# Decoder layer on eight cores: block 1's first normalisation and query product put ahead of the first softmax tile, and the last tile and tail reordered

## What was changed

No arithmetic is added or dropped. In all three lists block 1's first normalisation, its transposes and its query product are called before block 0's first softmax tile is worked on. Block 1's gated and normed product is made between the statistics of block 0's two tiles. The absolute sum of the first weight moves from the front into the first softmax tile, so the two weight means become one product and the two thresholds one instruction, both behind the second tile; the ternary halves are spread over later places. ScalarE's cross keys of block 1 and the spread of the values are cut in halves with other work between them. At the end of the softmax the last tile's transposes and probability product come before the feed-forward, and block 1's cross output in the middle of it. In the third normalisation of block 0 the moments come before the conversion of block 1's hidden values.

```diff
...
 
 
         turn_bank, mix_bank, row_bank = banks[0], banks[1][1], banks[1][0]
-        mean_bank = [big[:, 3, 0, 0:1], row_bank[:, 0, 0:1]]
         key_bank = [banks[0][0], big[:, 1, :, :]]
 
         names = """ident_in x0_in x1_in xT0_in xT1_in qw_in kw_in xpos_in small_in v_in g_in decay_in c0_in c1_in mean_in xq_in
...
                                            [(cT_in[n][:, kc, toks], kv_raw[:, 1, kc, :]) for kc in range(KC)])
                 mm.then_inc(S["vx_ps"], 1)
 
-            def weight_means(k):
+            def weight_means():
 
                 eng.wait_ge(S["w_zero"], 1)
-                eng.wait_ge(S["w_abs"], k + 1)
-                if k == 0:
-                    tile_done(eng, "rm", 1, 1)
-                else:
-                    done(eng, "qx", 1)
-                eng.matmul(mean_bank[k], all_mean[:, :], abs_sum[:, k:k + 1], start=True, stop=True)\
+                eng.wait_ge(S["w_abs"], 2)
+                done(eng, "qx", 1)
+                eng.matmul(row_bank[:, 0, 0:2], all_mean[:, :], abs_sum[:, :], start=True, stop=True)\
                    .then_inc(S["w_abs_all"], 1)
 
             def value_spread():
 
                 landed(eng, "pick_in")
                 done(eng, "vx_sb", 0)
-                done(eng, "w_thr", 0)
+                tile_done(eng, "rm", 1, 1)
                 for s in range(2):
                     mm = eng.matmul(big[:, 3, s, :], pick[:, s, :], vx[:, :], start=True, stop=True)
                 mm.then_inc(S["vd"], 1)
...
                 done(eng, "kx_sb", n)
                 if i == 0:
                     done(eng, "kx_sb", 1)
-                    eng.wait_ge(S["vbd"], 1)
+                    eng.wait_ge(S["vbd"], 2)
                 else:
                     eng.wait_ge(S["xd"], 2 * i)
                 for c in range(KC):
...
 
                 i = TP * n + t
                 landed(eng, "ones_in")
-                eng.wait_ge(S["vbd"], 1)
+                eng.wait_ge(S["vbd"], 2)
                 if i == 0:
                     tile_done(eng, "a1", 1, 1)
                 else:
...
                 landed(eng, "wfc_in")
                 tile_done(eng, "od", n, 1)
                 if n == 0:
-                    done(eng, "w_thr", 1)
+                    done(eng, "w_thr", 0)
                 else:
                     done(eng, "x2Tl", 0)
                 out_rows(n, lambda t: row_bank[:, t, :], lambda t, kc: oT[n][:, t, kc, :], wfc_sb, "o2")
...
             variances(0)
             ret_values(1, 1)
             ctx_keys(1)
-            weight_means(0)
             variances(1)
             ret_out(0)
             value_spread()
             ret_out(1)
             x1_transposes(0)
             cross_queries(0)
+            x1_transposes(1)
             cross_scores(0, 0)
+            cross_queries(1)
             shift_transposes(0, 0, 0)
             shift_transposes(0, 0, 1)
-            x1_transposes(1)
             cross_scores(0, 1)
             shift_transposes(0, 0, 2)
             shift_transposes(0, 0, 3)
-            cross_queries(1)
             prob_values(0, 0)
             shift_transposes(0, 1, 0)
             shift_transposes(0, 1, 1)
-            weight_means(1)
+            weight_means()
             cross_scores(1, 0)
             shift_transposes(0, 1, 2)
             shift_transposes(0, 1, 3)
...
             prob_values(1, 0)
             shift_transposes(1, 1, 0)
             shift_transposes(1, 1, 1)
-            x2_transposes(0)
             shift_transposes(1, 1, 2)
             shift_transposes(1, 1, 3)
+            x2_transposes(0)
+            prob_values(1, 1)
             feed_forward(0, 0)
             feed_forward(0, 1)
-            prob_values(1, 1)
+            cross_out(1)
             feed_forward(0, 2)
             feed_forward(0, 3)
-            cross_out(1)
             hidden_out(0, 0)
             x2_transposes(1)
             hidden_out(0, 1)
...
                 done(eng, "vl", n)
                 eng.activation(y_rstd[n][:, :, :], y_rstd[n][:, :, :], ACT.Exp, scale=-0.5).then_inc(S["vr"], 1)
 
-            def cross_keys(n):
+            def cross_keys(n, half):
 
                 done(eng, "kx_ps", n)
                 done(eng, "av", n)
-                for j in range(XJ):
+                for j in (2 * half, 2 * half + 1):
                     mm = eng.activation(kx[n][:, :, :, j, :],
                                         key_bank[n].rearrange("p c (s t) -> p c s t", t=SEQ),
                                         ACT.Copy, scale=small[:, j:j + 1])
-                mm.then_inc(S["kx_sb"], 1)
+                if half == 1:
+                    mm.then_inc(S["kx_sb"], 1)
 
             def cross_values():
                 done(eng, "vx_ps", 0)
                 copy(vx[:, :], row_bank[:, 0, :]).then_inc(S["vx_sb"], 1)
 
-            def cross_values_spread():
+            def cross_values_spread(h):
 
                 done(eng, "vd", 0)
                 eng.wait_ge(S["x_zero"], 1)
-                for h in range(2):
-                    rows = slice(h * SEQ, (h + 1) * SEQ)
-                    src = big[rows, 3, :, :].rearrange("p s c -> p (s c)").rearrange("p (a d) -> p a d", d=XD)
-                    for jj in range(2):
-                        dst = vx_bd[rows, :, :, :, :, jj, (2 * jj + h) * XD:(2 * jj + h + 1) * XD]
-                        mm = copy(dst.rearrange("p s n t g d -> p (s n t g) d"), src)
+                rows = slice(h * SEQ, (h + 1) * SEQ)
+                src = big[rows, 3, :, :].rearrange("p s c -> p (s c)").rearrange("p (a d) -> p a d", d=XD)
+                for jj in range(2):
+                    dst = vx_bd[rows, :, :, :, :, jj, (2 * jj + h) * XD:(2 * jj + h + 1) * XD]
+                    mm = copy(dst.rearrange("p s n t g d -> p (s n t g) d"), src)
                 mm.then_inc(S["vbd"], 1)
 
             def cross_queries(n):
...
             gate_tanh(1)
             input_high("cT", 0)
             input_high("cT", 1)
-            weight_signs(0)
             squares(0)
             eng.preload_act_table_set("natural_log_exp_and_others")
-            cross_keys(0)
+            cross_keys(0, 0)
+            cross_keys(0, 1)
             cross_values()
-            weight_sizes(0)
+            weight_signs(0)
             head_logs(0)
             head_rstd(0)
             squares(1)
-            cross_keys(1)
+            cross_keys(1, 0)
             head_logs(1)
             head_rstd(1)
-            cross_values_spread()
+            cross_keys(1, 1)
+            cross_values_spread(0)
             norm_rstd(0, 1)
+            cross_values_spread(1)
             high_part("x1T", 0)
+            norm_rstd(1, 1)
             cross_queries(0)
-            norm_rstd(1, 1)
+            high_part("x1T", 1)
             weight_signs(1)
+            cross_queries(1)
             exponent(0, 0, 0)
             exponent(0, 0, 1)
-            high_part("x1T", 1)
+            weight_sizes(0)
             exponent(0, 0, 2)
             exponent(0, 0, 3)
             weight_sizes(1)
-            cross_queries(1)
             weight_logs(0, 0)
             weight_inverses(0, 0)
             exponent(0, 1, 0)
...
             exponent(1, 1, 0)
             exponent(1, 1, 1)
             norm_rstd(0, 2)
-            high_part("x2T", 0)
             exponent(1, 1, 2)
             exponent(1, 1, 3)
+            high_part("x2T", 0)
             eng.preload_act_table_set("gelu_and_others")
             gelu(0, 0)
             gelu_high(0)
...
                 eng.tensor_tensor(oT[n][:, t, :, :], mix_bank[:, 0, :].rearrange("p (c s) -> p c s", c=KC),
                                   oT[n][:, t, :, :], ALU.mult).then_inc(S["od"], 1)
 
-            def thresholds(k):
-                done(eng, "w_abs_all", k)
-                eng.tensor_scalar(thr[:, k:k + 1], mean_bank[k], 0.7, None, ALU.mult).then_inc(S["w_thr"], 1)
+            def thresholds():
+                done(eng, "w_abs_all", 0)
+                eng.tensor_scalar(thr[:, :], row_bank[:, 0, 0:2], 0.7, None, ALU.mult).then_inc(S["w_thr"], 1)
 
             def ternary(k, half):
 
                 raw, o = ((w1_raw, w1q), (w2_raw, w2q))[k]
                 o = o[:, :, :].rearrange("p a b -> p (a b)")
                 part = slice(half * F * D // (2 * P), (half + 1) * F * D // (2 * P))
-                done(eng, "w_thr", k)
+                eng.wait_ge(S["w_thr"], 1)
                 eng.scalar_tensor_tensor(out=o[:, part], in0=raw[:, part], scalar=thr[:, k:k + 1], in1=o[:, part],
                                          op0=ALU.is_ge, op1=ALU.mult).then_inc(S[f"w_quant{k + 1}"], 1)
 
...
             decayed(1, 1)
             normed(0)
             gated(1)
-            thresholds(0)
             norm_sum(0, 1, 0)
             norm_stats(0, 1, 0)
+            normed(1)
             norm_sum(0, 1, 1)
             norm_stats(0, 1, 1)
             norm_moments(0, 1, 0)
             norm_moments(0, 1, 1)
-            normed(1)
```

(20 more changed lines are left out.)

## What the kernel has to compute

```python
x = layernorm(x + retention(x))        # 16 heads of 16, decay mask, per-head norm, silu gate, W_O
x = layernorm(x + cross(x, ctx))       # 32 query heads of 8 on 8 key/value groups
x = layernorm(x + ffn(x))              # 256 -> 1024 -> 256, exact gelu

# cross
score = einsum('bhqd,bhkd->bhqk', qh, kh) / sqrt(8)
out = einsum('bhqk,bhkd->bhqd', softmax(score), vh) @ Wfc.T + bfc

# ffn: both weights made ternary from their own mean
mask = abs(w) >= mean(abs(w)) * 0.7
wq = sign(w) * mask
out = gelu(x @ w1q.T + b1) @ w2q.T + b2
```

## Baseline

| | us |
|---|---|
| median of 3 runs | 112.18 (110.19 to 112.28) |
| profiled execution, its own time | 111.59 |
| its span, slowest core (core 4) | 109.6 |
| spans of all cores | 105.6 to 109.6 |
| mean granted TensorE clock, by core | 0.938 to 0.981 |

### Profiler output for the unedited kernel

How to read it: one execution, slowest core, us unless ns; L and a number is a source line. 1 busy time by engine, 2 the same in 40 slices (tenths; PEclk the granted TensorE clock), 3 DMA queues, 4 the chain that set the end, 5 groups by cost and what they waited for, 6 DMA issues and landing times.

```text
span 109.6 us, 3103 instructions; the slowest of 8 cores (105.6 to 109.6 us)
## 1 busy us (share of the span) xinstructions
PE 83.5 (76%) x1316; PEld 72.6 (66%) x1316; DVE 79.0 (72%) x131; ACT 58.6 (53%) x106; POOL 30.9 (28%) x38
## 2 busy tenths in 40 slices
PE   0069979999999936645799968993799865999900
PEld 0069969998967825525399767873699754999800
DVE  3948999964914773779999499699666287469781
ACT  4242275999999983183248635507696802056000
POOL 8600380699960005040000000000009038200340
PEclk9999999999999999999558999999999998599985
DMA  0998899700089100000000000000000000000022
GB/s 21 239 233 277 249 307 326 276 24 0 6 230 318 46 6 0 0 0 0 6 0 0 6 0 6 0 6 0 0 6 0 6 0 0 0 0 0 0 96 96
DMA packets 7324, 7.63 MB, mean 70 GB/s; under 512 B 1680, under 2 KB 6416, under 8 KB 7312
## 3 DMA queue, kind: packets, MB, share of 16 engines
q1 hardware_dynamic: 7040, 7.19, 21.4%
q10 hardware_dynamic: 272, 0.26, 0.9%
HBM read 6.92 MB, written 0.52 MB: 68 GB/s over the span
## 4 chain that ended last, share of the span: by engine, by line
PE 54%; DVE 25%; issue 5%; ACT 5%; DMA 5%; POOL 2%; POOLq 1%; DVEq 0%; ACTq 0%
PE pair L290 8%; PE pair L424 6%; PE big L290 6%; PE big L455 5%; PE big L277 5%; PE pair L277 5%; DMA heads_a<-in_wqk 5%; DVE heads_a L993 4%; DVE e_max L982 4%; PE pair L471 4%; PE pair L547 3%; PE pair L490 3%; PE pair L496 2%; PE big L344 2%; PE pair L375 2%
## 5 line engine op out<-in xcount | busy, mean ns | idle before, releaser
L747 ACT ACTIVATE heads_b<-pair 128x512 f32<-128x512 f32 x16 | 8.7, 591 | 7.8 <-PE pair L471 7.8
L1179 POOL TENSOR_TENSOR w_lo<-q_par,w_hi 128x512 fp32r<-128x512 f32 x2 | 2.6, 1291 | 32.8 <-ACT w_hi L625 32.7
L471 PE MATMUL pair<-ident,heads_a 128*128 128x128 f32 x64 | 9.5, 297 | 2.7 <-issue 2.7
L982 DVE TENSOR_REDUCE e_max<-big 128x16 f32<-128x1024 f32 x8 | 9.7, 1216 | 2.2 <-PE big L455 2.1
L471 PEld LDWEIGHTS pair<-ident,heads_a 128*128 128x128 f32 x64 | 7.6, 151 | 5.2 <-issue 5.2
L993 DVE TENSOR_TENSOR heads_a<-big,e_max 128x1024 f32<-128x1024 f32 x8 | 9.8, 1224 | 0.3
L547 PE MATMUL pair<-w2q,w_lo 128*128 128x256 f32 x32 | 9.6, 326 | 0.1
L547 PE MATMUL pair<-w2q,w_hi 128*128 128x256 f32 x32 | 9.1, 313 | 0.0
L290 PE MATMUL big<-T_hi,w_hi 128*128 128x256 f32 x8 | 2.5, 410 | 6.5 <-ACT w_hi L625 6.5
L547 PEld LDWEIGHTS pair<-w2q,w_lo 128*128 128x128 f32 x32 | 7.0, 219 | 0.4 <-DVE w_lo L1034 0.3
L277 PE MATMUL big<-T_lo,w1q 128*128 128x256 f32 x32 | 6.8, 295 | 0.5 <-DVE T_lo L876 0.5
(11 more groups left out here) (152 smaller groups left out, 245.6 us busy)
## 6 DMA issues: line engine op xcount, KB each, us to landing
w_raw<-in_w SPq DMA_DIRECT2D x2, 1024.0 KB, 8.5
xT_in<-in_xt SPq DMA_DIRECT2D x2, 256.0 KB, 5.0
decay<-in_c_decay SPq DMA_DIRECT2D x1, 512.0 KB, 8.3
cT_in<-in_ct SPq DMA_DIRECT2D x2, 256.0 KB, 6.2
x_in<-in_x SPq DMA_DIRECT2D x2, 256.0 KB, 8.4
out<-x_b SPq DMA_DIRECT2D x4, 128.0 KB, 1.8
heads_a<-in_wqk ACTq DMA_DIRECT2D x1, 256.0 KB, 4.9
heads_a<-in_wqk SPq DMA_DIRECT2D x1, 256.0 KB, 5.9
```

The lines of the kernel that those rows point to most:

```text
L471: mm = eng.transpose(turn_bank[r % 2][:, q // 2, q % 2 * P:(q % 2 + 1) * P], flat[:, (4 * r + q) * P:(4 * r + q + 1) * P], ident[:, :])
L747: eng.activation(pT[i % 2][:, r, :, :, :].rearrange("p a b c -> p (a b c)"), turn_bank[r % 2].rearrange("p a b -> p (a b)"), ACT.Exp, scal ...
L982: eng.tensor_reduce(e_max[n][:, heads], score_rows(half), AX.X, ALU.max).then_inc(S["xm"], 1)
```

## Timing with the edit

The kernel now needs 5.3% less time.

| | before | after |
|---|---|---|
| median, us (range, runs) | 111.36 (110.19 to 112.28, 4) | 104.97 (104.2 to 110.53, 4) |
| ratio | | 0.947 (95%: 0.937 to 0.958) |
| profiled execution, own time | 111.59 | 104.2 |
| spans of the eight cores | 105.6 to 109.6 | 99.4 to 102.2 |
| mean granted TensorE clock, by core | 0.938 to 0.981 | 0.989 to 1.000 |

The highest time after, 110.53 us, is a disturbed run (mean clock of 0.82 to 0.83 on one die), and since the ratio leaves such runs out it is not the quotient of the two medians. The kernel is 5.3% faster, about 5.9 us.

A forecast was written before the change was run, and what follows sets the result against it. The prediction took a chain passing between engines to bound the kernel. The 6.5 us of span gained by the end of block 0's output, less 0.5 us for missed waits, gave 112.2 - 6.0 = 106.2 us, range 103.8 to 109.2.

The forecast's parts named there:

- The first maximum: First softmax maximum on VectorE, at 47.92 us before: claimed to start near 47.6 us, no later than before.
- Block 1's output product: Front: claimed to start near 39.3 instead of 40.51 us, with block 1's normalised product made between block 0's statistics steps.
- The strongest way to a slower kernel: First maximum about 2.5 us late, feed-forward's hidden work delayed, TensorE's clock no better: about 114.8 us; slower given 0.04.
- Third tile 2.7 us earlier: Softmax: third tile's maximum near 60.5 instead of 63.2 us; moved ternary halves take back about 0.4 us.
- the second score product: Softmax, TensorE: claimed to fall from 2.02 to about 1.1 us at full clock, the query product filling idle time.
- Feed-forward 1.2 us earlier: Tail: block 0 gains only about 1.2 us, as the last probability product (2.05 us) stands ahead of the feed-forward.
- the cross output 5.5: Tail: block 1's cross output claimed to start near 80 instead of 85.46 us, not waiting for the whole feed-forward.
- block 1's transposes 5.4: Tail: block 1's transposes, which left TensorE idle for 2.04 us, claimed to come near 86 instead of 91.37 us.
- the end of block 0's output 6.5: Tail: block 0's output claimed to end near 89 instead of 95.5 us.
- The output's second half: Tail: second half of block 0's output, without gap and low clock, claimed to take about 2.0 us instead of 3.31.
- What follows keeps its length: Behind the end of block 0's output: length claimed unchanged, so 6.5 us of span remain as gain.
- missed waits: Allowance in the total: 0.5 us taken off the 6.5 us gain for waits that the prediction missed.

## Looking back

### Why the prediction was right in its total, and where it missed

**The main cause.** The kernel took 104.97 us instead of 111.36 (ratio 0.947), and the profile's eight cores ended 6.8 us earlier (medians, measured from block 0's output product). Two causes make this up: the order of the work, 4.2 us, and TensorE's clock, 2.6 us. Of the order, 0.7 us are the front's, about 0.6 the early moments', and the largest part, 2.8 us, is the tail's: block 1's cross output now starts 2.4 us behind the start of block 0's feed-forward instead of 6.5 us. With the reordered last tile and tail alone in the old kernel, the kernel took 107.48 us, ratio 0.969; with the front alone 109.36 us, ratio 0.986. On TensorE the normalisation chain behind the cross output (VectorE, GpSimd, VectorE: 4.7 us in the old order) is now covered by half of the feed-forward's first products and half of the output product. TensorE's idle time ahead of block 1's second transposes fell from 2.04 to 0.25 us. The tail was tried only as one bundle. That the early cross output carries it, more than the early probability product, is read from the traces, and isn't separated by a run.

**The clock.** In the old kernel, on the core with the longest span, the granted clock was 0.50 (the level of 1.2 GHz) from 52 to 58 us, behind an idle time of 2.69 us, and 0.57 on average from 92 to 96 us, behind one of 2.04 us. In the profiled execution of the new kernel no slice of that core lies below 0.9. The Trainium skill, page "TensorE: Matmul & The Clock Gate", Part 1, describes a gate set by how busy the engine has been lately, with a halved clock as the default that "activity releases"; the traces agree with its two levels. Products that nobody reads, put into those two idle times of the old kernel (2.4 us and 1.9 us), brought 108.65 us, ratio 0.976 (0.968 to 0.984). So the clock cannot be all: 0.947 lies outside. Four of that kernel's eight cores kept the full clock throughout. They ended 69.9 us behind block 0's output product, against 72.5 for the old kernel and 65.7 for the new one. The first difference is the clock's share, the second the order's.

**The first maximum, forecast no later than before: right.** It came 0.6 us earlier (12.1 to 11.5 us behind block 0's output product, medians of eight cores). Block 1's sums, statistics and their application already stood ahead of it in the old kernel, on VectorE and ScalarE; what came in front of it was its low part (0.69 us) and, on TensorE, its transposes. Block 1's output product, which starts 1.2 us earlier as forecast, paid for that. The strongest way to a slower kernel had the first maximum wait for the whole of block 1's normalisation, 2.5 us late. There was no such wait to add.

**Third tile 2.7 us earlier, with 0.4 us given back: the size about right (2.2 us), the reason only in part.** The step to full clock was as forecast: the second score product took 1.12 us, where 1.1 had been forecast. But the prediction took the rest from work that leaves the hand-overs between tiles: VectorE's low part, a ternary half, and TensorE's query product. On the core that it read, the low part and the ternary half ahead of the second tile had not delayed that tile: VectorE still waited 0.22 us for the slow score product behind them. At full clock the old order took 13.0 us from the first to the third maximum and the new one 12.7, so leaving the hand-overs is worth 0.3 us net, and the clock 1.3 us of the 2.2. With the query product of block 1 alone put back behind the first tile, TensorE idled for 2.80 us, the clock was 0.57 from 52 to 58 us, the score product took 2.02 us again, and the third maximum came 2.4 us later. The kernel then took 106.26 us, ratio 0.957. As far as these kernels show, the product's new place gives its gain by filling the idle time, far more than by a shorter path to the first probability product.

**Feed-forward 1.2 us earlier, the cross output 5.5, block 1's transposes 5.4, the end of block 0's output 6.5: close to the medians.** Measured 1.0, 5.0 and 4.9, and 6.2 us at the end of block 1's feed-forward. The output's second half took 1.92 us (forecast: 2.0).

**"What follows keeps its length": wrong.** The distance from the end of block 1's feed-forward to the end of the span fell from 9.7 to 9.1 us (medians of eight cores). The prediction had the diff's move of block 0's moments (the step from the statistics of its third normalisation to mean and variance) before it and gave it nothing. VectorE works in order: with late moments GpSimd's power (the inverse root of the variance) ends late, the apply step idles 0.61 us for it, and block 1's sum queues behind. With only the moments put back the distance was 9.6 to 9.7 us on every core. That kernel's time, 105.26 us (ratio 0.947, 0.938 to 0.955), can't be told from the changed one's, so the 0.6 us rest on the profile.

**The sum was read from one core, and its total is in part luck.** The core with the longest span before (109.6 us, mean clock 0.938) had both stretches of low clock. In the same execution another core took 105.6 us at 0.981: its second half of the output ran at full clock (1.92 us). Between the slowest cores of the two profiles the third maximum came 3.1 us earlier, the cross output 6.1, the end of block 1's feed-forward 7.4 and the end 8.1, all from block 0's output product; the forecasts, made for such a core, were 2.3, 5.5, 6.5 (end of block 0's output) and 6.5. So up to the end of the feed-forward they were 0.6 to 0.9 us short for the core that they were read from, and that core stood 1.1 us behind the median one. Then 0.5 us were taken off for missed waits, for which no run shows a place, and the 0.6 us of the moments were left out. Two readings were slightly off as well: the old second half of the output ended at 95.85 us, not near 95.5, and the old last probability product took 1.91 us of the chain, not 2.05. These errors largely cancel: the forecast gain of 6.0 us meets the timed runs' 5.9, while the medians of the profiles differ by 6.8 us.

### What to carry to other kernels

When an independent block's work is moved ahead of a stage, look first for idle time of the same engine there: 2 us of real products in a wait of 2.7 us cost the first softmax tile nothing, and in the profile of the changed kernel all eight cores then kept TensorE's clock. Where the next stage hangs on a long chain over slow engines, start the chain as early as its inputs allow and keep independent products back to cover it. A forecast made from the slowest core counts that core's clock losses as if every execution had them; put a core of the same execution that kept its clock beside it. To tell order from clock in a result, compare cores that kept the full clock in both kernels.

### What the runs showed of the hardware

- In the old kernel the granted clock fell to half behind an idle time of TensorE of 2.69 us (0.50 from 52 to 58 us on the slowest core), and behind one of 2.04 us in six of eight cores, while two kept it, in one execution.
- The same idle times do not settle it. With the front of the change alone, TensorE's longest wait from block 0's output product to the second score product was 1.41 us on all eight cores alike, and three of eight cores had a clock of 0.66 from 51 to 56 us where five had 1.00. With the moments alone put back two of eight cores fell there, behind the same waits. Such a fall made the third maximum 1.3 to 1.5 us later.
- Even useless products hold the clock where they stand: with 2.43 us of them in the first wait and 1.89 us in the second the kernel gained 2.4%, but four of eight cores lost the clock in a third place, between the two. Too much of them costs more than it brings: 4.15 us in the first wait and 3.19 us in the second left 0.7%.
- An f32 product of 128x128 by 128x256 took 0.46 us at full clock and shows as two records.
